# Three buffers of table blocks and five of gathered rows, in place of two and six

## The edit

The blocks of a turn get a third buffer and the gathered rows lose their sixth. The blocks of turn 2 are loaded right after the entries, and in turn i SyncE loads the blocks of turn i+2 in place of those of turn i+1.

```diff
-GOTS = 6
+GOTS = 5
+WINS = 3
...
-        window = [mb(f"window{par}", [P, OCT, WIN], BF16) for par in range(2)]
+        window = [mb(f"window{s}", [P, OCT, WIN], BF16) for s in range(WINS)]
...
-        window_in = sems("window_in_even", "window_in_odd")
+        window_in = sems(*[f"window_in{s}" for s in range(WINS)])
...
             def load_windows(i):
-                par = i % 2
+                s = i % WINS
                 at = pairs_of(sp, window_at, i)
                 for k in range(OCT):
-                    sp.dma_start(window[par][:, k, :], src_table_b[bass.ds(at[k], 1), :, :].rearrange("a p f -> p (a f)")
-                                 ).then_inc(window_in[par], 16)
+                    sp.dma_start(window[s][:, k, :], src_table_b[bass.ds(at[k], 1), :, :].rearrange("a p f -> p (a f)")
+                                 ).then_inc(window_in[s], 16)
...
             for n in range(2, 1 + PIECES):
                 load_entries(n)
+            for i in range(2, WINS):
+                load_windows(i)
             for i in range(TURNS):
-                if 1 <= i < TURNS - 1:
+                if 1 <= i < TURNS - WINS + 1:
                     sp.wait_ge(hidden_ps_ready, i * QUAD)
-                    load_windows(i + 1)
+                    load_windows(i + WINS - 1)
...
             def hidden_of(i, d):
                 par, q = i % 2, d // 2
                 if d == 0:
-                    pe.wait_ge(window_in[par], (i // 2 + 1) * (16 * OCT))
+                    pe.wait_ge(window_in[i % WINS], (i // WINS + 1) * (16 * OCT))
...
-                        t.matmul(o, onehot_T[i % TURNED][0:LO, k, :], window[par][0:LO, k, part * H1:(part + 1) * H1],
+                        t.matmul(o, onehot_T[i % TURNED][0:LO, k, :], window[i % WINS][0:LO, k, part * H1:(part + 1) * H1],
                                  start=(part == 0), stop=False)
```

## The computation

```python
h = relu(layernorm(x))
feat = concat([h[src], edge_attr, h[dst]])          # 144 wide
s = relu(feat @ W_att1.T + b_att1) @ W_att2.T + b_att2
alpha = softmax of s over the edges of one src
msg = segment_sum(alpha * (h @ W_lin.T + b_lin)[dst], src)
out = x + where(degree > 0, GRU(h, msg), h)
```

## The kernel as it stood

| | |
|---|---|
| median of 3 runs | 1256.04 us (1252.97 to 1260.65) |
| the profiled execution | 1254.04 us |
| its span | 1252.2 us |
| VectorE busy | 741.0 us (59%) |
| GpSimd busy | 882.5 us (70%) |
| TensorE matmul busy | 606.4 us (48%) |
| ScalarE busy | 362.0 us (29%) |

### Profiler output for the unedited kernel

The page is one execution under the profiler, slowest core; times in us unless marked ns, Lnnn a source line. Parts: engine busy times, 40 slices in busy tenths (PEclk is TensorE's granted clock), DMA queues, the critical chain, the costliest instruction groups (busy, mean ns, idle before and its releaser), DMA issues.

```text
span 1252.2 us, 20835 instructions
## 1 busy us (share of the span) xinstructions
PE 606.4 (48%) x5439; PEld 495.0 (40%) x5439; DVE 741.0 (59%) x2964; ACT 362.0 (29%) x1391; POOL 882.5 (70%) x872
## 2 busy tenths in 40 slices
PE   0322222110000000004798878899888888889783
PEld 0100000000000000003687667778777767768672
DVE  8964232323313131003688888888887788888756
ACT  0221111110000000001444444444444444444442
POOL 3777777777777777776777777777777777777001
PEclk9999999999999999999778988877877888886766
DMA  9212010101000000007765555555556555556300
GB/s 310 86 27 54 19 41 14 45 10 45 10 10 11 11 10 11 10 11 275 221 171 164 157 161 156 163 165 148 160 164 166 165 157 153 164 164 139 63 2 26
DMA packets 105328, 126.52 MB, mean 101 GB/s; under 512 B 21294, under 2 KB 88716, under 8 KB 103802
## 3 DMA queue, kind: packets, MB, share of 16 engines
q1 hardware_dynamic: 70490, 69.82, 18.7%
q0 software_dynamic: 34432, 52.44, 16.9%
q10 hardware_dynamic: 288, 2.93, 0.6%
HBM read 107.55 MB, written 17.55 MB: 100 GB/s over the span
## 4 chain that ended last, share of the span: by engine, by line
POOL 33%; DVE 26%; issue 19%; PE 9%; ACT 5%; DMA 3%; ACTq 3%; SPq 1%; DVEq 0%; POOLq 0%
POOL sorted_rows L424 33%; DVE acc L1101 7%; DVE weighed L1021 5%; DVE onehot L1004 4%; ACT accs L571 3%; DVE tops L1043 3%; PE psum L691 2%; ACTq L561 2%; PE psum L694 2%; DMA window<-src_table 2%; PE psum L735 1%; SPq L391 1%; DVE hidden L1014 1%; PE psum L672 1%; DVE runs L1053 1%
## 5 line engine op out<-in xcount | busy, mean ns | idle before, releaser
L438 POOL DMA_INDIRECT got<-dst_table,entries x440 | 455.3, 1035 | 138.9 <-issue 122.8
L424 POOL DMA_INDIRECT sorted_rows<-pay,addr x416 | 415.3, 998 | 144.4 <-issue 126.5
L691 PE MATMUL psum<-window,onehot_T 125*128 125x144 bf16 x1320 | 190.3, 264 | 20.4 <-DMA window<-src_table 13.3
L672 PE MATMUL psum<-ident_b,onehot 128*126 128x128 bf16 x440 | 57.2, 267 | 290.4 <-DVE onehot L1004 290.4
L694 PE MATMUL psum<-edge_w,feat_T 100*128 100x144 bf16 x1320 | 191.5, 265 | 0.0
L672 PEld LDWEIGHTS psum<-ident_b,onehot 128*126 128x126 bf16 x440 | 45.5, 176 | 296.9 <-DVE onehot L1004 291.9
L735 PE MATMUL psum<-scaled,onehot_f 128*125 128x65 f32 x880 | 131.4, 304 | 31.6 <-DVE acc L1101 27.6
L868 DVE TENSOR_TENSOR edge_rest<-edges,pay 128x256 f32<-128x256 f32 (+2 forms) x27 | 11.2, 413 | 227.9 <-ACT pay L465 227.9
L735 PEld LDWEIGHTS psum<-scaled,onehot_f 128*125 128x125 f32 x880 | 121.8, 218 | 36.8 <-DVE acc L1101 32.2
L661 PE MATMUL psum<-wp,hcT 65*128 65x480 f32 x50 | 48.5, 1073 | 169.8 <-ACT hcT L478 169.8
L691 PEld LDWEIGHTS psum<-window,onehot_T 125*128 125x128 bf16 x1320 | 120.5, 118 | 25.4 <-DMA window<-src_table 14.0
(11 more groups left out here) (187 smaller groups left out, 943.3 us busy)
## 6 DMA issues: line engine op xcount, KB each, us to landing
window<-src_table SPq DMA_DIRECT2D x440, 108.0 KB
got<-dst_table,entries POOLq DMA_INDIRECT x440
sorted_rows<-pay,addr POOLq DMA_INDIRECT x416, 2.1
entries<-sorted_rows SPq DMA_DIRECT2D x4, 1352.0 KB, 10.9
sorted_rows<-pad_rows SPq DMA_DIRECT2D x2, 1430.0 KB, 12.5
sorted_rows<-pad_rows ACTq DMA_DIRECT2D x2, 1430.0 KB, 14.2
src_table<-tab_split SPq DMA_DIRECT2D x5, 540.0 KB
dst_table<-tab_dst SPq DMA_DIRECT2D x5, 507.8 KB
```

The costliest lines, as they stand in the source:

```text
L424: g.indirect_dma_start(sorted_rows, bass.IndirectOffsetOnAxis(ap=addr[0:lanes, CUTS[c] + k:CUTS[c] + k + 1], axis=0), pay[s][0:lanes, k, : ...
L438: g.indirect_dma_start(got[s][:, k, :], None, dst_table, bass.IndirectOffsetOnAxis(ap=entries[:, i * OCT + k, C_DST:C_DST + 1].bitcast(U32 ...
L672: t.transpose(onehot_ps[q][:, k % QUAD, :], onehot[i % TURNED][:, k, :], ident_b[:, :])
L691: t.matmul(o, onehot_T[i % TURNED][0:LO, k, :], window[par][0:LO, k, part * H1:(part + 1) * H1], start=(part == 0), stop=False)
```

## Timing with the edit

The edit hardly moved the run time (-0.49%).

| | median of 20 runs | lowest to highest |
|---|---|---|
| kernel before | 1256.84 us | 1251.21 to 1260.9 |
| changed kernel | 1250.82 us | 1244.34 to 1256.57 |

The ratio is 0.9951, with a 95% interval of 0.9937 to 0.9966: 6.0 us less. Single executions of either kernel spread over 10 us, so one pair of traces can hide the gain. This pair does: the profiled execution of the changed kernel took 1253.61 us, with a span of 1251.8 us against 1252.2.

The account below looks back on a forecast made before the run. VectorE, 83 to 86% busy, was taken to set the pace of the steady turns. From 1256 us, 3 us off at turn 2 and 3 us off at the third and fourth block waits gave 1250 us, range 1243 to 1259.

Parts of the forecast that it names:

- The fifth buffer less costs nothing on the path: Steady turns: a gather starts one turn later, some 14 us are left before its rows are wanted; cost 0 us.
- the eighth gather of a turn: Steady turns, GpSimd: gather of 0.95 us drawn out to 1.85 us until the scaling ends and a buffer comes free.
- Blocks loaded a turn sooner take 3 us off at turn 2: TensorE's 4.9 us wait for table blocks near 602 us: removed until turn 2's gathered rows become the limit; 3 us.
- The third and fourth waits for blocks: TensorE's waits near 620 (0.8 us) and 1166 us (3.3 us) go, part of the fourth returns in the drain; 3 us.
- the two terms of 3 us: TensorE's waits for table blocks: 3 us off near 602 us, and 3 us off near 620 and 1166 us together.
- The other side: Gathered rows land late when transfers crowd; ten waits of 1.5 us give 1271 us; chance of over 1% slower 0.08.

## Looking back

### Why the prediction was right in time and wrong in cause

**The time.** I forecast 1250 us, within 1243 to 1259, and most likely a move of less than 1%. Measured were 1250.82 us and a ratio of 0.9951. Size and direction came out by luck: the cause is another than the one I gave.

**The main cause.** With five buffers of gathered rows GpSimd's closing step, a DRAIN at the end of its program, takes 3.71 us, with six it takes 6.98 us, and GpSimd is the last engine to close. All five traces with six buffers have the one figure and all six with five the other, within 2 ns, whatever else was changed. That is 3.27 us of the 6.0 measured. With the fifth buffer but only two buffers of blocks the kernel took 1249.06 us against 1254.05, the whole gain; five kernels with six buffers, the kernel before among them, lie at ratios of 0.9988 to 1.0, and six timings of kernels with five at 0.9941 to 0.9964.

**"The fifth buffer less costs nothing on the path."** This is the step that failed, by what it left out. I weighed the smaller lead of the gathers and did not ask what the sixth buffer itself cost, nor look behind VectorE's last instruction, where the chain of waits begins: between that and the span's end lay 6.1 us in the kernel before, with SyncE done 4.1 us before GpSimd. The term I set at zero is a gain of 3.3 us at the close.

Its reason was misread as well, though the slack is there. I said that the eighth gather of a turn is drawn out to 1.85 us until the scaling ends and a buffer comes free. It is held until the scaling ends, but not for a buffer: the same happens to the fifth gather at 810.08 us, and in turns 7 to 49 of the kernel before no group waited for a buffer. The buffer for the group at 902.82 us had been free for a turn. The rows of that group were wanted at 918.6 us, not 921.9, so 11 us were left and not 14. What the fifth buffer less did is to make such waits real, in 25 of 43 turns, and to cap the lead: from the issue of a turn's first four gathers to VectorE's first use of them, 5.1 to 13.0 us passed in those turns, for 3.9 to 20.8 before. Where a group waits, the turn lasts 10.88 us instead of 10.96. With six buffers and only the lead cut to that of five, 28 of 43 turns had this shape and the kernel took 1254.47 us against 1256.24 (ratio 0.9966 to 1.0011). 28 turns of 0.08 us make 2.2 us as a bound; the interval includes zero.

**"Blocks loaded a turn sooner take 3 us off at turn 2."** No trace shows it. At turn 2 TensorE waited 6.3 us for its blocks, for 4.9 before, and turn 2 began at 607.2 us for 604.1. Over all traces this wait is 5.4 to 6.3 us with the early load and 4.9 to 8.5 with the late one, and turn 2 begins 34.7 to 36.5 and 34.2 to 36.6 us after the first gather. I counted the wait as if it came from the moment of issue. It came from the transfers: the DMA engines are 90% busy at 306 GB/s from 566 to 605 us in both kernels. I had capped the term by the gathered rows, but not by the shared bandwidth.

**"The third and fourth waits for blocks, near 620 and 1166 us, bring 3 us."** Both are absent from all five traces with the early load, which the forecast had right. But they are no fixed cost of the late load: 4.1 us in the first trace of the kernel before, 0 to 4.2 us in the five other traces with it, and the kernel with two buffers of blocks and five of gathered rows had neither. Loading the blocks as late as before, with three buffers, kept the gain (ratio 0.9964); loading them early with six buffers of gathered rows, in a kernel that leaves x out of two sums to make room, gave 0.9988, with an interval that includes 1. So the two terms of 3 us that made up my sum are not there in the times, up to some 0.3%.

**The other side.** I named late gathered rows, 1271 us, as the strongest way to a slower kernel. In the steady turns none came late: the waits for them were 19.4 us for 17.7, all three in the start.

**What stays open.** Why the closing step has 3.27 us more with a sixth buffer is not shown. One instruction more or less in GpSimd's program, the number of semaphores and the lead of the gathers are excluded by runs; four or seven buffers were not tried. The rest of the gain goes mostly with TensorE's granted clock, 0.893 in the mean with five buffers and 0.888 with six: at the same clock I estimate 3.8 us (3.2 to 4.3) between the two kinds, from 226 executions. Whether the fifth buffer less raises the clock, or these executions had it by chance, is not shown; nor is a part of the 0.08 us in a turn.

### What to carry to other kernels

Split a change that moves two things into its halves before believing either: here the half meant to pay did nothing measurable, and the half given up for it brought the gain. Look at what stands between the last instruction of the chain and the end of the span, as the closing step of one engine took 3.7 or 7.0 us here and went with the number of buffers that its DMAs write. Before an earlier load is counted as a gain, look at how busy the DMA engines are at that time: here they were 90% busy, and the earlier load gained nothing that shows. A pause that the view puts down to another engine is a wait only if it is longer than the usual one: 0.30 us here was none, 0.81 us was one. Where single executions spread over 10 us, one pair of traces shows mechanisms and not gains.

### What the runs showed of the hardware

- GpSimd's closing DRAIN was 6.975 to 6.977 us in five traces of kernels that gather into six buffers and 3.708 to 3.710 us in six traces with five. The last gathers had been issued 70 to 90 us before it.
- One instruction more or less in GpSimd's program, and 13 or 15 semaphores signalled by its DMAs, moved that step by 2 ns at most.
- A gather that GpSimd issues takes 0.95 us, with 0.30 us to the next. One that runs while VectorE scales (two inputs, 128x512 f32) is held and ends about 0.03 us after the scaling, so it takes up to 1.87 us in the kernel before: this is so in 35 to 40 of 43 turns in each of the eleven traces. The rest are almost all gathers that had begun only 0.1 us before the scaling, and these take their 0.95 us. The scaling takes 674 to 690 ns in all traces.
- A group of gathers that waits for its buffer starts 0.84 us after the end of the scaling that frees it.
- A steady turn has two shapes: 10.96 us where no group waits for its buffer, 10.88 us where one does. Both occur in kernels with five and with six buffers; the kernel before alone never left the first.
